# Attention operands: one DMA for each doubled row group, from a source that repeats, 8 DMAs in a batch instead of 12

### What is the reference?

```python
# x, ctx: (8, 256, 256); NH = 16 heads of HD = 16
def xattn(q, c, Wq, bq, Wk, bk, Wv, bv):
    qw = split_heads(q @ Wq + bq); kw = split_heads(c @ Wk + bk); vw = split_heads(c @ Wv + bv)
    scores = einsum('bhqd,bhkd->bhqk', qw, kw) / sqrt(HD)
    return merge_heads(einsum('bhqk,bhkd->bhqd', softmax(scores), vw))

x = x + xattn(layernorm(x), ctx, ...) @ Wo + bo
x = x + ffn0(layernorm(x))       # 8 experts, top 2
x = x + xattn(layernorm(x), ctx, ...)
x = x + ffn1(layernorm(x))       # 8 experts, 1 to 6 per token
```

### What does the change do?

For each of `qs` and `ks`, the part that stands twice is written to two adjacent groups of 16 partitions by one DMA of 256 KB, whose source is broadcast over a new outermost dimension of 2 with step zero, and whose destination is 32 partitions of 8 KB. The part that stands once is written by a DMA of 128 KB as before. In `ks` the order of the parts becomes low, high, high, so that the two copies of the high part are adjacent. A batch takes 8 DMAs in place of 12, and the semaphores' counts follow. `stack`, which the projection uses for batches 0 and 1, stays, with the new order for `ks`.

```diff
@@ -166,7 +166,7 @@
 
     def kinds(self, n):
 
-        return (self.qs, (0, 0, 1)) if n == 0 else (self.ks, (0, 1, 0))
+        return (self.qs, (0, 0, 1)) if n == 0 else (self.ks, (1, 0, 0))
 
     def stack(self, sp, n, b, part, j, src, done):
 
@@ -177,11 +177,18 @@
                 sp.dma_start(bufs[b % NBUF][row:row + HD, :, :].bitcast(F32), src).then_inc(done, 16)
 
     def load(self, sp, b):
+
         for n, done in enumerate((self.q_in, self.k_in)):
-            for j in range(2):
-                for part in range(2):
-                    src = self.parts[2 * n + part][b, j].rearrange("(d p) s -> d p s", p=NP)
-                    self.stack(sp, n, b, part, j, src, done[b % NBUF])
+            bufs, kinds = self.kinds(n)
+            for part in range(2):
+                copies = kinds.count(part)
+                for j in range(2):
+                    row = 64 * j + HD * kinds.index(part)
+                    src = self.parts[2 * n + part][b, j].rearrange("(d p) s -> d (p s)", p=NP)
+                    if copies > 1:
+                        src = src.unsqueeze(0).to_broadcast([copies, HD, NP * S])
+                    dst = bufs[b % NBUF][row:row + HD * copies, :, :].bitcast(F32).rearrange("r p s -> r (p s)")
+                    sp.dma_start(dst, src).then_inc(done[b % NBUF], 16)
 
     def load_ones(self, sp, ones, done):
         for n in range(NBUF):
@@ -192,8 +199,8 @@
     def wait(self, eng, b):
         loads = b // NBUF + (b % NBUF >= DIRECT)
         if loads:
-            eng.wait_ge(self.q_in[b % NBUF], 96 * loads)
-            eng.wait_ge(self.k_in[b % NBUF], 96 * loads)
+            eng.wait_ge(self.q_in[b % NBUF], 64 * loads)
+            eng.wait_ge(self.k_in[b % NBUF], 64 * loads)
 
 
 def three_products(pe, out, lhs, rhs, terms, start, stop):
```

### What did one profiled run look like?

One profiled execution on the slowest core, in us unless ns is written; L12 is line 12 of the kernel. 1 busy time (PEld: TensorE's weight loads), 2 busy tenths in 40 slices (PEclk: granted clock), 3 DMA queues, 4 the chain that ended last, 5 costly groups with the idle time before them and its releaser, 6 DMA issues. The chain is left out here.

```text
span 1182.9 us, 21678 instructions
## 1 busy us (share of the span) xinstructions
PE 915.6 (77%) x7424; PEld 807.5 (68%) x7424; DVE 706.3 (60%) x1602; ACT 501.6 (42%) x1188; POOL 404.4 (34%) x447
## 2 busy tenths in 40 slices
PE   6779998733566766276899967328999999999995
PEld 5766665732556656266666537328999999999995
DVE  6767781878344443176778628665466566556552
ACT  4526665241333232034266545305355455545441
POOL 3130000118466666321000020373444444444443
PEclk9957998755789899589589865558999999999998
DMA  9877710530254444497878008003244244242222
GB/s 244 243 121 105 104 20 2 179 98 1 67 116 85 92 88 65 102 199 203 123 104 114 2 8 278 6 2 100 48 107 110 40 111 100 51 110 45 40 38 39
DMA packets 78075, 109.78 MB, mean 93 GB/s; under 512 B 9772, under 2 KB 67244, under 8 KB 75692
## 3 DMA queue, kind: packets, MB, share of 16 engines
q1 hardware_dynamic: 59052, 82.57, 30.4%
q0 software_dynamic: 18944, 26.23, 13.3%
HBM read 66.03 MB, written 36.04 MB: 86 GB/s over the span
## 5 line engine op out<-in xcount | busy, mean ns | idle before, releaser
L205 PE MATMUL m1experts_pg<-m1experts_xh,m_gh 128*112 128x256 f32 x672 | 189.0, 281 | 1.4 <-DVE m1experts_xl L1380 1.4
L206 PE MATMUL m1experts_pg<-m1experts_xh,m_gl 128*112 128x256 f32 x672 | 189.0, 281 | 0.0
L207 PE MATMUL m1experts_pg<-m1experts_xl,m_gh 128*112 128x256 f32 x672 | 188.9, 281 | 0.0
L1242 POOL DMA_INDIRECT out<-m1experts_ys,m1experts_sidx x56 | 90.2, 1611 | 119.6 <-DMA out<-m1experts_ys,m1experts_sidx 90.8
L205 PEld LDWEIGHTS m1experts_pg<-m1experts_xh,m_gh 128*112 128x112 f32 x672 | 118.5, 176 | 1.8 <-DVE m1experts_xl L1380 1.8
L207 PEld LDWEIGHTS m1experts_pg<-m1experts_xl,m_gh 128*112 128x112 f32 x672 | 118.2, 176 | 0.0
L206 PEld LDWEIGHTS m1experts_pg<-m1experts_xh,m_gl 128*112 128x112 f32 x672 | 118.2, 176 | 0.0
L1341 ACT ACTIVATE m1experts_sg<-m1experts_pg 112x256 f32<-112x256 f32 x168 | 63.9, 381 | 118.3 <-PE m1experts_pg L207 106.6
L1388 DVE TENSOR_TENSOR m1experts_hl<-m1experts_hf,m1experts_hh 112x256 fp32r<-112x256 f32 x168 | 71.2, 424 | 61.0 <-ACT m1experts_hh L1345 61.0
L1345 ACT ACTIVATE m1experts_hh<-m1experts_hf 112x256 fp32r<-112x256 f32 x168 | 70.2, 418 | 67.5 <-DVE m1experts_hf L1384 66.3
L1305 PE MATMUL m1experts_py<-m_dh,m1experts_hh 112*128 112x256 f32 x336 | 95.7, 285 | 0.0
(11 more groups left out here) (369 smaller groups left out, 2423.7 us busy)
## 6 DMA issues: line engine op xcount, KB each, us to landing
m_graw<-in_gu SPq DMA_DIRECT2D x8, 1344.0 KB, 6.7
m_draw<-in_dn SPq DMA_DIRECT2D x8, 672.0 KB, 8.6
m_graw<-in_gu SPq DMA_DIRECT2D x8, 512.0 KB, 3.9
a0heads_qs<-qh SPq DMA_DIRECT2D x24, 128.0 KB, 4.1
a0heads_ks<-kh SPq DMA_DIRECT2D x24, 128.0 KB, 7.3
a1heads_qs<-qh SPq DMA_DIRECT2D x24, 128.0 KB, 4.0
a1heads_ks<-kh SPq DMA_DIRECT2D x24, 128.0 KB, 7.4
acc<-m0route_zeros SPq DMA_DIRECT2D x1, 2176.0 KB, 10.9
```

The lines of the kernel that those rows point to most:

```text
L205: pe.matmul(out, lh, rh, start=start and a == 0, stop=False)
L206: pe.matmul(out, ll, rh, start=False, stop=False)
L207: last = pe.matmul(out, lh, rl, start=False, stop=stop and a == n - 1)
L1242: pool.indirect_dma_start(out=acc[t % len(acc)], out_offset=bass.IndirectOffsetOnAxis(ap=sidx[:, t:t + 1], axis=0), in_=ys[:, t, :], in_of ...
```

### How long did it take before?

| | |
|---|---|
| time, median of 3 runs | 1188.91 us (1181.82 to 1190.32) |
| profiled execution, time | 1184.66 us |
| profiled execution, span | 1182.9 us |
| granted TensorE clock, mean | 0.841 |
| TensorE, VectorE, ScalarE busy | 77%, 60%, 42% |
| first attention (stretch 64.5 to 200 us) | TensorE busy 122.69 us of 135.50 us |
| second attention (stretch 564.4 to 700 us) | TensorE busy 125.58 us of 135.60 us |
| DMA engines in 564.4 to 700 us | 53% busy, 72 GB/s |
| TensorE waits in the second attention for the maxima's DMA | 2.7 us in 3 waits |

### What was expected?

The prediction took load batches on two engines as the bound: six batches of 24.5 us put each attention 60 us later, 120 for both, against 1187 us without any wait for loads. It forecast 1310 us, range 1245 to 1400.

### Faster or slower?

The edit cost 10.5% of the run time.

The changed kernel takes 1307.7 us, median of 4 runs (1301.52 to 1313.77), against 1187.49 us before (median of 4). The ratio is 1.1049, 95% interval 1.0998 to 1.11: slower by 10%. A ratio compares only the executions in the faster of two states that one program shows, while a median takes in all of them, so the two can differ a little. The profiled execution took 1313.77 us with a span of 1312.0 us, 129.1 us longer than the span of before. It is the slowest of the four, so its 129.1 us are somewhat more than the 120.2 us between the medians.

The account below looks back on a forecast made before the run.

Parts of the forecast that it names:

- How many engines: Loads of doubled groups: a DMA uses as many engines as its outer count, so two carry 4 x 256 KB, 524 KB each.
- The length of a batch: Load batch of 8 DMAs: 27 us at 21 GB/s an engine, 21 if an engine alone is faster; 24.5 taken.
- the bound from the traces: DMA engine rate: 2.1 MB on all 16 engines in 8.0 - 1.8 us, 21 GB/s each.
- The doubled term: Doubled DMAs of a batch: 4 x 256 KB on two engines at 21 GB/s each, 25 us.
- the single one: Single-group DMAs of a batch: 1 to 2 us on top of the doubled ones.
- Six batches in a row: Second attention: six batches from 565 us put the sixth's transposed scores at 713 us against 653.35; 60 us per attention.
- Nothing hides it: Load queue in the attention: maxima travel in the same queue behind the loads, so nothing hides a batch's 24.5 us.
- The tail is unchanged: Attention after its sixth batch: no change in time, beside the 60 us added per attention.
- What was removed: SyncE queue: the issue time of the four DMAs removed, 4 x 0.4 us, is off the path.

### Why was the prediction right?

The prediction was 1310 us, in a range of 1245 to 1400, and 1307.7 us were measured.

**The main cause.** Each doubled group was written by a DMA whose source has an outermost dimension of count 2, and two of the core's sixteen DMA engines carried it. A batch of loads then takes 24.25 us where it took 12, longer than the 14 to 15 us that the computation of a batch takes, and the six batches that each attention loads set its length: 194.7 and 189.9 us in place of 128.8 and 133.0. Two runs isolate it. With the same repeated source but the sixteen rows outermost, which pairs the rows of q and k wrongly but moves the same bytes, sixteen engines work and the kernel takes 1185.66 us, against 1183.28 us for the kernel before, run beside it. With the count of 2 outermost and two real copies in DRAM, so that nothing repeats, it takes 1309.31 us against the changed kernel's 1307.7.

**How many engines: right.** The prediction read the engines from small packets: sixteen for a load, eight for the row of maxima whose destination is 8 x 256. The changed kernel has 1440 fewer packets under 512 B, as many as go when each of its 48 doubled DMAs leaves two and every other load sixteen, and a DMA share of 0.13 where only doubled groups move. The Trainium skill, "DMA: Bandwidth & Descriptors", section "Why a DMA increments its semaphore by 16 and not by 1", says that the engine count is the largest number up to 16 that divides the outermost counts, those above 1, of both sides; sixteen, eight and two all agree.

**The length of a batch: right by two terms that were off in opposite directions.** It took 21 GB/s for an engine, from one large DMA on all sixteen, as the bound from the traces, which makes 25 us of the four doubled DMAs, 1 to 2 us for the four single ones, and settled on 24.5 us because an engine alone might be faster. Measured are 55 GB/s for two engines, so 4 x 262,144 bytes / 54 to 55 GB/s = 19 us, and 24.25 us in all. The 19 us are worked out from that rate. The remaining 5 us are put down to the single groups and the maxima: before, twelve single loads moved at 122 GB/s, 1.07 us each, so four make an estimated 4.3 us. The doubled term was sized 6 us too long at the bound, and the single one some 3 us too short; that the two partly cancel, and that 24.5, chosen between 21 and 27, came so near to 24.25, is luck.

**Six batches in a row: right.** The prediction put the sixth batch's transposed scores 60 us later in each attention. In the second attention they start at 784.89 us, 147.8 us after its first scores, where they started after 88.95 us (+58.9); in the first at 147.4 us where it was 87.6 (+59.8). While TensorE waited it was also granted less clock, a mean of 0.64 over these 147.8 us where it was 0.81, and its own work grew from 82.4 to 97.7 us; it still stood idle for some 50 us, so the clock did not set the length.

**"Nothing hides it": right in outcome, but the reason given was the smaller part.** The prediction said that the maxima travel behind the loads in one queue. With the maxima issued from ScalarE's queue the kernel still takes 1285.57 us: 22 us of the 120 came from that order, and some 98 remain, with the two engines at work almost without a pause (the DMA share never fell below 0.10, and two of sixteen are 0.125). The wait shows at the maxima, as the first thing TensorE needs from the crowded engines, and that is not yet the cause.

**"The tail is unchanged": not contradicted.** In the profiled execution, after the sixth batch, the first attention needs 47.3 us to its last transposed scores where it needed 41.2, at a granted clock of 0.68 in place of 0.96; the second needs 42.1 where it needed 44.1 (0.81 and 0.77). With two real copies in DRAM, where the loads are as slow, the first attention's tail took 40.5 us at 0.87. So the 6 us of the first attention follow the granted clock of one execution and are not shown to belong to the change. The rest of the difference, 6 us, lies outside the attentions.

**What was removed was worth nothing.** Four issues of 0.42 us a batch left a queue that had waited for VectorE anyway, 67.6 us in the second attention. Even a batch that lands in 10 us on sixteen engines gives no time: before the change TensorE had waited only 2.7 us for the maxima in the second attention.

### What carries over to other kernels?

Before merging DMAs, look at the outermost count of both sides: a leading dimension of 2, repeated or real, left two engines of sixteen here and made 1 MB take some 19 us (an estimate from the 54 to 55 GB/s that they moved). Put the larger count outermost where the layout allows it (here it would have paired the rows wrongly), or keep separate DMAs, and check the small packets of a DMA and the DMA share: 0.13 with work under way is two engines. Where a small DMA that a compute engine waits for shares engines with bulk loads, price the bulk first; moving the small one to another queue won back 22 of 120 us here.

### What did the runs show of the hardware?

- One DMA engine moved 27 GB/s into SBUF when two worked alone (55 GB/s at a share of 0.13), though in the kernel before sixteen engines, writing groups of 16 partitions, moved 122 GB/s together, 7.6 each (564.4 to 577.4 us).
- Issuing a DMA from SyncE took 0.42 us in the kernel before. In the changed kernel, with earlier ones unfinished, two issues of 128 KB loads took 9.05 us together at 655.24 us. That the unfinished ones held the issuing queue is a reading and was not isolated.
- With q alone loaded by two engines, 74 to 78 us of loss remained, more than half. The loads of a batch took 18.5 us, as the sum without overlap had it, but the DMA engines then paused (share 0.01 at 683 to 689 us) until the next row of maxima was made, so that a pair of batches took 43.4 us and not 37.
